# A fused attention and LayerNorm kernel: the first group's q and k projections made together, chunk by chunk

## The chip, the cores and the metric

The kernel runs on the 8 cores of one Trainium2 chip (two dies, cores 0 to 3 and 4 to 7). The 128 graphs are dealt out, 16 to a core, and every core has all weights; no core waits for another. The metric is the device time of the slowest core in microseconds. A core has TensorE (PE, matrix products), VectorE (DVE), ScalarE (ACT), GpSimd (POOL) and SyncE (SP, which here only issues DMAs).

## What is computed

```python
def _L0_gnn_ref(x, mask, Wq, bq, Wk, bk, Wv, bv, Wo, bo):   # x (128, 64, 512), 16 heads of 32
    q = heads(x @ Wq + bq)
    k = heads(x @ Wk + bk)
    v = heads(x @ Wv + bv)
    scores = jnp.einsum('bhqd,bhkd->bhqk', q, k) * scale
    scores = jnp.where(mask[:, None] == 0, -jnp.inf, scores)
    attn = jax.nn.softmax(scores, axis=-1)
    out = jnp.einsum('bhqk,bhkd->bhqd', attn, v)
    out = out.transpose(0, 2, 1, 3).reshape(b, s, D_MODEL)
    return out @ Wo + bo
x = _layernorm(x + _L0_gnn_ref(x, adj, ...), axis=-1)
```

## The kernel before

A core has 1,024 tokens in 8 pairs of graphs (128 tokens each, `p` = 0 to 7), in two groups of four pairs (512 tokens). The 512 features are 4 chunks (`c`) of 128. Each fp32 operand of a projection is split into a rounded high part and a remainder (`x_hi`, `x_lo`, `w_hi`, `w_lo`), and a product is three matmuls, hi·hi, hi·lo and lo·hi, added up in PSUM. ACT makes the high parts (`weight_hi`, `split_hi`), DVE the remainders (`weight_lo`, `split_lo`; POOL for the very first chunk).

PSUM has eight banks: `ps_s` (four, for k of the first group, then the scores) and `ps_rest` (four, handed round among all other jobs by the table `TURNS`; `bank_free` lets a job wait until the bank's last user has been read out). Each engine runs a list written out by hand at the end of its block, in order, with semaphore waits inside the helpers; nothing is reordered by a scheduler.

The start. PE runs four `WARM_UP` matmuls of zeros (line 865) while the first data comes. Then come q of group 0 (`project_first_chunk`, chunk 0 in two halves of 256 tokens, lines 743 to 752; `project_first_q` for chunks 1 to 3, lines 760 to 768, all four output blocks side by side), `value_bias_rows` (line 776: an fp32 matmul of ones with a diagonal of the value bias, which POOL makes in `scores0` and ACT copies to `bv_rows`), k of group 0 (`project_first_k`, one output block at a time, lines 729 to 731), q of group 1 with the scores of pairs between (`score`, line 823), and then k of group 1, `project_v`, `attend` (line 840) and `project_out` (lines 858 to 862), interleaved.

Loads. SP issues nearly all of them in one queue: x chunk 0 in two halves, then x and Wq chunk by chunk, all of Wk, x of group 1, the adjacency, Wv, Wo, the output bias and the residual rows `resid`. ACT's own queue issues Wq chunk 0 and the bias columns (lines 467, 468). Later SP issues `transpose_across` (moves of 32x512 blocks of the probabilities) and the stores.

Behind the scores, for each pair: DVE `mask_scores` and `find_max`, POOL `shift`, ACT `exponential`, DVE `sum_rows`, POOL `divide`, DVE `transpose_blocks`, ACT `copy_diagonal`, SP `transpose_across`, PE `attend`. POOL also runs `add_output_bias` on `resid`, which waits for the residual rows.

## Time and profile before

| | |
|---|---|
| time, median of 3 runs | 118.1 us (118.08, 118.10, 120.42) |
| the profiled execution's own time | 118.43 us |
| its span on the slowest core (core 7) | 116.9 us (all cores 115.3 to 116.9) |
| PE busy | 110.2 us (94%), 1,442 records |
| PE weight loads | 87.8 us (75%) |
| DVE, ACT, POOL busy | 73.6, 57.7, 52.8 us |
| chain that ended last | PE 89%, DMA 3%, issue 2% |
| DMA | 13.32 MB, mean 114 GB/s |

A span is from a core's first instruction to its last; the device time has 1.53 us more around it (118.43 - 116.9). Matmuls are pipelined and their recorded ends overlap, so what one costs is read from the distance between starts, not from its duration. An fp32 matmul (warm-up, value bias) stands in the trace as two records. Rows of the form "x4" are four records merged, first start and summed length.

### The profile page before, as it was taken

The page shows a single profiled execution, that of the slowest core. Times are in us where ns is not written, and L with a number is a line of the kernel's source. Part 1 is how long each engine was busy: PE and PEld are TensorE (multiplying, and loading weights), DVE is VectorE, ACT ScalarE, POOL GpSimd, SP SyncE. Part 2 cuts the span into 40 slices and gives each one's busy share as a digit, 9 for nine tenths or more (in the row PEclk, how much of TensorE's full clock was granted, in tenths as well). Part 3 has the DMA queues.
Part 4 walks back from the last instruction along what each step waited for, and adds up shares of the span by engine and source line. Part 5 has one row for each costly group of instructions (what it writes and reads, how often), then busy time and mean ns, then how long its engine had stood idle before and what let it go on. Part 6 is the DMA issues. An engine that isn't in the chain of part 4 may idle for free.

```text
span 116.9 us, 3327 instructions; the slowest of 8 cores (115.3 to 116.9 us)
## 1 busy us (share of the span) xinstructions
PE 110.2 (94%) x1442; PEld 87.8 (75%) x1442; DVE 73.6 (63%) x103; ACT 57.7 (49%) x88; POOL 52.8 (45%) x61
## 2 busy tenths in 40 slices
PE   7899999999999999999999999999999999999910
PEld 2499887888877888787887788787878878778910
DVE  0426680397538949481985999899898974233551
ACT  4434665998622452536335038533396269334520
POOL 0350000000199999915561391954819972403240
PEclk9999999999999999999999999999999999999998
DMA  2989999998960000123002101104221204540213
GB/s 63 244 237 313 300 295 365 269 231 186 296 257 8 0 0 0 36 61 88 6 0 53 48 6 45 51 0 133 52 50 46 93 19 129 165 147 0 90 48 132
DMA packets 8862, 13.32 MB, mean 114 GB/s; under 512 B 1296, under 2 KB 3600, under 8 KB 8848
## 3 DMA queue, kind: packets, MB, share of 16 engines
q1 hardware_dynamic: 8560, 12.85, 38.1%
q10 hardware_dynamic: 288, 0.27, 0.8%
q8 instruction: 11, 0.18, 0.7%
q14 instruction: 3, 0.02, 0.1%
HBM read 8.92 MB, written 2.10 MB: 94 GB/s over the span
## 4 chain that ended last, share of the span: by engine, by line
PE 89%; DMA 3%; issue 2%; ACT 1%; POOL 1%; POOLq 1%; DVE 0%; DVEq 0%
PE ps_rest L729 14%; PE ps_rest L730 12%; PE ps_rest L731 12%; PE ps_rest L858 6%; PE ps_s L823 6%; PE ps_rest L859 6%; PE ps_rest L862 5%; PE ps_rest L840 5%; PE ps_s L729 3%; PE ps_s L731 3%; PE ps_s L730 3%; DMA x_raw<-in_xT 3%; PE ps_rest L760 2%; PE ps_rest L764 2%; PE ps_rest L768 2%
## 5 line engine op out<-in xcount | busy, mean ns | idle before, releaser
L325 POOL TENSOR_TENSOR resid<-resid,bo_rows 128x512 f32<-128x512 f32 x8 | 10.1, 1288 | 24.2 <-DMA resid<-in_x 24.2
L858 PE MATMUL ps_rest<-wo_hi,oT_hi 128*128 128x512 f32 (+1 forms) x36 | 13.5, 383 | 0.0
L859 PE MATMUL ps_rest<-wo_lo,oT_hi 128*128 128x512 f32 (+1 forms) x36 | 13.0, 368 | 0.0
L729 PE MATMUL ps_rest<-wv_hi,x_hi 128*128 128x512 f32 x32 | 12.8, 400 | 0.0
L730 PE MATMUL ps_rest<-wv_lo,x_hi 128*128 128x512 f32 x32 | 12.5, 390 | 0.0
L731 PE MATMUL ps_rest<-wv_hi,x_lo 128*128 128x512 f32 x32 | 12.5, 389 | 0.0
L446 ACT COPY w_stage<-w_stage 128x1024 f32<-128x1024 f32 x8 | 8.4, 1046 | 7.1 <-DVE w_stage L608 7.1
L316 POOL TENSOR_TENSOR x_raw<-x_raw,row_inv 128x1024 f32<-128x1024 f32 x5 | 9.5, 1906 | 5.2 <-DVE row_inv L599 5.2
L309 POOL TENSOR_TENSOR x_raw<-x_raw,row_max 128x1024 f32<-128x1024 f32 x5 | 9.5, 1905 | 4.3 <-DVE row_max L593 4.3
L452 ACT CAST oT_hi<-ps_rest 128x512 fp32r<-128x512 f32 x8 | 4.7, 588 | 12.2 <-PE ps_rest L840 12.1
L428 ACT ACTIVATE qT<-ps_rest,biases 128x512 f32<-128x512 f32 x8 | 5.3, 691 | 9.7 <-PE ps_rest L731 8.4
L575 DVE TENSOR_TENSOR v_sb<-ps_rest,bv_rows 128x512 f32<-128x512 f32 x8 | 5.4, 681 | 6.9 <-PE ps_rest L731 6.8
L862 PE MATMUL ps_rest<-wo_hi,oT_lo 128*128 128x512 f32 (+1 forms) x36 | 8.8, 366 | 0.0
L464 ACT ACTIVATE resid<-resid,scaled_mean,rstd 128x512 f32<-128x512 f32 x7 | 5.7, 816 | 5.4 <-POOL scaled_mean L346 5.4
L597 DVE TENSOR_REDUCE row_sum<-x_raw 128x16 f32<-128x1024 f32 x5 | 6.1, 1213 | 3.6 <-ACT x_raw L437 3.6
L858 PEld LDWEIGHTS ps_rest<-wo_hi,oT_hi 128*128 128x128 f32 x36 | 6.8, 188 | 1.4
L620 DVE SCALAR_TENSOR_TENSOR resid<-ps_rest,resid 128x512 f32<-128x512 f32 x7 | 4.8, 689 | 4.6 <-PE ps_rest L862 4.6
L316 POOL TENSOR_TENSOR scores<-scores,row_inv 128x1024 f32<-128x1024 f32 x3 | 5.7, 1904 | 4.4 <-DVE row_inv L599 4.4
L840 PEld LDWEIGHTS ps_rest<-w_stage,v_sb 64*32 64x32 f32 x512 | 5.6, 105 | 2.8 <-issue 2.8
L859 PEld LDWEIGHTS ps_rest<-wo_lo,oT_hi 128*128 128x128 f32 x36 | 6.8, 189 | 1.0
L823 PEld LDWEIGHTS ps_s<-kT,qT 32*64 32x64 f32 x512 | 6.2, 130 | 1.8 <-issue 1.4
L608 DVE STREAM_TRANSPOSE w_stage<-x_raw 128x1024 f32<-128x1024 f32 x5 | 6.2, 1238 | 1.9 <-POOL x_raw L316 1.9
(87 smaller groups left out, 266.1 us busy)
## 6 DMA issues: line engine op xcount, KB each, us to landing
resid<-in_x SPq DMA_DIRECT2D x4, 512.0 KB, 13.8
w_stage<-w_stage SPq DMA_DIRECT2D x32, 64.0 KB, 2.0
x_raw<-in_xT SPq DMA_DIRECT2D x7, 256.0 KB, 7.9
out<-resid SPq DMA_DIRECT2D x7, 256.0 KB, 2.1
w_stage<-in_Wk SPq DMA_DIRECT2D x4, 256.0 KB, 8.9
w_stage<-in_Wv SPq DMA_DIRECT2D x4, 256.0 KB, 7.0
x_raw<-in_Wo SPq DMA_DIRECT2D x4, 256.0 KB, 8.0
w_stage<-in_Wq SPq DMA_DIRECT2D x3, 256.0 KB, 7.4
```

The lines of the kernel that those rows point to most:

```text
L309: nc.gpsimd.tensor_tensor(scores[p % SB], scores[p % SB], row_max[:, p % SB, :].unsqueeze(2).to_broadcast([P, HEADS, NODES]), ALU.subtract ...
L316: nc.gpsimd.tensor_tensor(scores[p % SB], scores[p % SB], row_inv[:, p % SB, :].unsqueeze(2).to_broadcast([P, HEADS, NODES]), ALU.mult).th ...
L325: nc.gpsimd.tensor_tensor(resid[:, p, :], resid[:, p, :], bo_rows[:], ALU.add).then_inc(resid_biased, 1)
L446: nc.scalar.copy(probsT[p % 2], blocksT[p % 2]).then_inc(diagonal_ready, 1)
L729: nc.tensor.matmul(dst, l_hi, r_hi, start=c == 0, stop=False)
L730: nc.tensor.matmul(dst, l_hi, r_lo, start=False, stop=False)
L731: return nc.tensor.matmul(dst, l_lo, r_hi, start=False, stop=c == CH - 1)
L823: last = nc.tensor.matmul(ps_s[b * NODES:(b + 1) * NODES, r, c * NODES:(c + 1) * NODES], qT[rows, p // GP, c, batch_tokens(p, b)], kT[rows ...
L840: last = nc.tensor.matmul(ps_p[attention_banks(p)[b]][r * DH:(r + 1) * DH, c * NODES:(c + 1) * NODES], v_sb[rows, p % VB, h * DH:(h + 1) * ...
L858: nc.tensor.matmul(bank, hi[:, c], w_hi["o"][:, c, cols], start=c == 0, stop=False)
L859: nc.tensor.matmul(bank, hi[:, c], w_lo["o"][:, c, cols], start=False, stop=False)
L862: last = nc.tensor.matmul(bank, lo[:, c], w_hi["o"][:, c, cols], start=False, stop=c == CH - 1)
```

## The change

- **Loads (SP).** Wq chunk 0 moves from ACT's queue to SP's, between the two halves of x chunk 0; Wk is no longer behind all of Wq but goes chunk by chunk with it; the bias columns go behind Wk.
- **PE.** Two warm-up matmuls of 64 columns more. Chunk by chunk, q into the four banks of `ps_rest` and k into the four of `ps_s`; the last chunk of k one output block at a time (`end_first_k`). The value-bias matmul goes. Later jobs are put in another order and `TURNS` with them: `score(2)` and `score(3)` and all k of group 1 come before `attend(0)`.
- **Value bias.** The diagonal (POOL), its matmul (PE) and its copy (ACT) go. A DMA writes the bias column by column into a DRAM row `bv_row` (512 elements of 4 bytes), and a second one spreads the row over 128 partitions, behind a wait on SP.
- **Read-out.** k of group 0 is read by DVE (`first_k_to_sbuf`), no longer by ACT; ACT first makes the high parts of x of group 1 and Wv, then reads q.
- **Order.** The lists of DVE, ACT, POOL and SP follow. On SP, `store(1)` stands ahead of `transpose_across(5)` and `store(2)` ahead of `transpose_across(6)`.

```diff
+            load_first_x(0)
+            load_chunk("q", Wq, 0)
+            load_first_x(1)
+            load_chunk("k", Wk, 0)
             for c in range(1, CH):
                 sp.dma_start(x_raw[:, 0, c, :].rearrange("p (g n) -> p g n", g=HG), xT[:, 0:HG, c, :]
                              ).then_inc(x_first_in[c], 16)
-                sp.dma_start(staged["q"][:, c, :], Wq[c * P:(c + 1) * P, :]).then_inc(w_in["q"][c], 16)
-            load_weight("k", Wk)
+                load_chunk("q", Wq, c)
+                load_chunk("k", Wk, c)
+            sp.dma_start(biases[:], bias_cols).then_inc(biases_in, 16)
...
             load_weight("o", Wo)
+            sp.dma_start(bv_row.rearrange("(c p) -> p c", c=CH), bias_cols[:, 2, :],
+                         allow_slow_non_contiguous=True).then_inc(bv_row_in, 16)
             sp.dma_start(bo_rows[:], bo.partition_broadcast(P)).then_inc(bo_in, 16)
...
+            sp.wait_ge(bv_row_in, 16)
+            sp.dma_start(bv_rows[:], bv_row.partition_broadcast(P)).then_inc(bv_in, 16)
             for i in range(0, 4):
                 transpose_across(i)
...
-            act.dma_start(staged["q"][:, 0, :], Wq[0:P, :]).then_inc(w_in["q"][0], 16)
-            act.dma_start(biases[:], bias_cols).then_inc(biases_in, 16)
...
+            def first_k_to_sbuf(m):
+                if m == 0:
+                    dve.wait_ge(biases_in, 16)
+                dve.wait_ge(qk_done, CH + m + 1)
+                nc.vector.tensor_scalar(kT[:, 0, m, :], ps_s[:, m, :], bk_col[:, m:m + 1], None,
+                                        ALU.add).then_inc(first_k_out, 1)
...
-                pe.wait_ge(qk_out, (p // GP + 1) * QK)
+                if p < GP:
+                    pe.wait_ge(qk_out, CH)
+                    pe.wait_ge(first_k_out, CH)
+                else:
+                    pe.wait_ge(qk_out, out_count("k", 2 * CH - 1))
...
-            for _ in range(WARM_UP):
-                nc.tensor.matmul(ps_p[0][:1, :D // 2], nc.const_aps.tensor(0.0, [P, 1]),
-                                 nc.const_aps.tensor(0.0, [P, D // 2]), start=True, stop=True)
+            for cols in (D // 2,) * WARM_UP + (NODES, NODES):
+                nc.tensor.matmul(ps_p[0][:1, :cols], nc.const_aps.tensor(0.0, [P, 1]),
+                                 nc.const_aps.tensor(0.0, [P, cols]), start=True, stop=True)
             project_first_chunk()
-            for i in range(1, 4):
-                project_first_q(i)
-            value_bias_rows()
-            for i in range(0, 4):
-                project_first_k(i)
+            project_first("k", 0)
+            project_first("q", 1)
+            project_first("k", 1)
+            project_first("q", 2)
+            project_first("k", 2)
+            project_first("q", 3)
+            for i in range(0, 4):
+                end_first_k(i)
```

`project_first(kind, c)` waits for the chunk's `x_hi` and `w_hi`, runs four hi·hi matmuls, waits for `x_lo`, runs four, waits for `w_lo`, runs four. The rows below are the program's instructions in order, a line number (of its own kernel), the tiles and the moving shape.

TensorE from its first instruction, before: warm-up (866), q chunk 0 in two halves (743 to 752), q chunk 1 (760 to 768).

```order
L866 MATMUL ps_rest<-const-float32-0.0 1x256 x4
L743 MATMUL ps_rest<-x_hi,wq_hi 128x256 x4
L747 MATMUL ps_rest<-x_lo,wq_hi 128x256 x4
L752 MATMUL ps_rest<-x_hi,wq_lo 128x256 x4
L743 MATMUL ps_rest<-x_hi,wq_hi 128x256 x4
L747 MATMUL ps_rest<-x_lo,wq_hi 128x256 x4
L752 MATMUL ps_rest<-x_hi,wq_lo 128x256 x4
L760 MATMUL ps_rest<-x_hi,wq_hi 128x512 x4
L764 MATMUL ps_rest<-x_lo,wq_hi 128x512 x4
L768 MATMUL ps_rest<-x_hi,wq_lo 128x512 x4
```

TensorE from the same place, now: warm-up (873), q chunk 0 (772 to 781), k chunk 0 (746 to 757 into `ps_s`), q chunk 1 (the same lines into `ps_rest`).

```order
L873 MATMUL ps_rest<-const-float32-0.0 1x256 x4
L873 MATMUL ps_rest<-const-float32-0.0 1x64 x2
L772 MATMUL ps_rest<-x_hi,wq_hi 128x256 x4
L776 MATMUL ps_rest<-x_lo,wq_hi 128x256 x4
L781 MATMUL ps_rest<-x_hi,wq_lo 128x256 x4
L772 MATMUL ps_rest<-x_hi,wq_hi 128x256 x4
L776 MATMUL ps_rest<-x_lo,wq_hi 128x256 x4
L781 MATMUL ps_rest<-x_hi,wq_lo 128x256 x4
L746 MATMUL ps_s<-x_hi,wk_hi 128x512 x4
L753 MATMUL ps_s<-x_lo,wk_hi 128x512 x4
L757 MATMUL ps_s<-x_hi,wk_lo 128x512 x4
L746 MATMUL ps_rest<-x_hi,wq_hi 128x512 x4
```

Twelve matmuls of k now stand between chunk 0 and chunk 1 of q, and two short warm-ups ahead of chunk 0.

SyncE's first loads, before:

```order
L254 DMA x_raw<-in_xT 128x256 x2
L257 DMA x_raw<-in_xT 128x2x256
L259 DMA w_stage<-in_Wq 128x512
L257 DMA x_raw<-in_xT 128x2x256
L259 DMA w_stage<-in_Wq 128x512
```

and now:

```order
L259 DMA x_raw<-in_xT 128x256
L256 DMA w_stage<-in_Wq 128x512
L259 DMA x_raw<-in_xT 128x256
L256 DMA w_stage<-in_Wk 128x512
L267 DMA x_raw<-in_xT 128x2x256
L256 DMA w_stage<-in_Wq 128x512
L256 DMA w_stage<-in_Wk 128x512
```

Wq chunk 1 was the fourth load of this queue and is now the sixth; Wq chunk 0, which stood on ACT's queue, is the second.

TensorE around `attend(0)`, before: the end of k of group 1 (731), the attention (840), the scores of pair 3 (823), and the next projection.

```order
L729 MATMUL ps_rest<-x_hi,wk_hi 128x512
L730 MATMUL ps_rest<-x_lo,wk_hi 128x512
L731 MATMUL ps_rest<-x_hi,wk_lo 128x512
L840 MATMUL ps_rest<-w_stage,v_sb 32x64 x32
L823 MATMUL ps_s<-kT,qT 64x64 x32
L729 MATMUL ps_rest<-x_hi,wk_hi 128x512
```

and now:

```order
L735 MATMUL ps_rest<-x_hi,wk_hi 128x512
L736 MATMUL ps_rest<-x_lo,wk_hi 128x512
L737 MATMUL ps_rest<-x_hi,wk_lo 128x512
L847 MATMUL ps_rest<-w_stage,v_sb 32x64 x32
L735 MATMUL ps_rest<-wv_hi,x_hi 128x512
L736 MATMUL ps_rest<-wv_lo,x_hi 128x512
```

The scores of pair 3 no longer touch `attend(0)`; they stand earlier by themselves, with projections on both sides. The places where a `score` or an `attend` is followed by a projection were twelve and are thirteen.

## Rows read from the trace of the kernel before

**Rows 1.** The page's busy times, and the list of TensorE's waits
```profile
PE 110.2 (94%) x1442; PEld 87.8 (75%) x1442; DVE 73.6 (63%) x103; ACT 57.7 (49%) x88; POOL 52.8 (45%) x61
...
PE ps_rest L743 <- ACT wq_hi L417: 0.5, 1, 0.5
```

**Rows 2.** Span and mean granted clock of two cores
```profile
core 6: 116.6 us, clock 0.995
core 7: 116.9 us, clock 0.996
```

**Rows 3.** Timeline, core 7, TensorE's start: start, us, operation, count [idle before]
```profile
0.83 3.57 PE L866 MATMUL ps_rest<-const-float32-0.0 128*1 128x256 f32 x8 [0.83 <-PEq L926]
4.94 1.19 PE L743 MATMUL ps_rest<-x_hi,wq_hi 128*128 128x256 f32 x4 [0.54 <-ACT wq_hi L417]
...
9.34 1.00 PE L752 MATMUL ps_rest<-x_hi,wq_lo 128*128 128x256 f32 x4
10.17 0.63 PE L760 MATMUL ps_rest<-x_hi,wq_hi 128*128 128x512 f32 x2
```

**Rows 4.** The same timeline on core 6
```profile
4.44 1.19 PE L743 MATMUL ps_rest<-x_hi,wq_hi 128*128 128x256 f32 x4
...
6.27 0.64 PE L752 MATMUL ps_rest<-x_hi,wq_lo 128*128 128x256 f32 x4
...
7.71 0.64 PE L752 MATMUL ps_rest<-x_hi,wq_lo 128*128 128x256 f32 x4
9.71 1.17 PE L760 MATMUL ps_rest<-x_hi,wq_hi 128*128 128x512 f32 x4 [1.36 <-ACT wq_hi L417]
```

**Rows 5.** The same timeline on core 0
```profile
4.79 1.19 PE L743 MATMUL ps_rest<-x_hi,wq_hi 128*128 128x256 f32 x4 [0.38 <-ACT wq_hi L417]
...
6.33 0.64 PE L752 MATMUL ps_rest<-x_hi,wq_lo 128*128 128x256 f32 x4
```

**Rows 6.** Timeline, core 7: the issue of the first loads
```profile
0.79 0.85 SPq L254 DMA_DIRECT2D x_raw<-in_xT  x2
0.80 0.41 ACTq L467 DMA_DIRECT2D w_stage<-in_Wq  x1
```

**Rows 7.** Timeline, core 7, ScalarE: x chunk 1 and x chunk 2
```profile
5.65 0.62 ACT L412 CAST x_hi<-x_raw 128x512 fp32r<-128x512 f32 x1
...
9.71 0.62 ACT L412 CAST x_hi<-x_raw 128x512 fp32r<-128x512 f32 x1 [0.97 <-DMA x_raw<-in_xT]
```

**Rows 8.** Timeline, core 7, TensorE around the value-bias matmul
```profile
17.44 1.07 PE L768 MATMUL ps_rest<-x_hi,wq_lo 128*128 128x512 f32 x4
18.35 1.02 PE L776 MATMUL ps_s<-scores,const-float32-1.0 128*128 128x512 f32 x2
...
19.43 0.39 PE L730 MATMUL ps_s<-x_lo,wk_hi 128*128 128x512 f32 x1
```

**Rows 9.** Timeline, core 7, TensorE around attention of pair 0
```profile
54.88 0.39 PE L731 MATMUL ps_rest<-x_hi,wk_lo 128*128 128x512 f32 x1
55.20 0.86 PE L840 MATMUL ps_rest<-w_stage,v_sb 64*32 64x64 f32 x64
55.99 0.91 PE L823 MATMUL ps_s<-kT,qT 32*64 32x64 f32 x64
56.83 0.50 PE L729 MATMUL ps_rest<-x_hi,wk_hi 128*128 128x512 f32 x1
57.17 0.40 PE L730 MATMUL ps_rest<-x_lo,wk_hi 128*128 128x512 f32 x1
```

**Rows 10.** Timeline, core 7: GpSimd's bias rows; VectorE's read of a PSUM bank
```profile
31.75 5.02 POOL L325 TENSOR_TENSOR resid<-resid,bo_rows 128x512 f32<-128x512 f32 x4 [24.22 <-DMA resid<-in_x]
...
43.35 0.69 DVE L575 TENSOR_TENSOR v_sb<-ps_rest,bv_rows 128x512 f32<-128x512 f32 x1 [1.64 <-PE ps_rest L731]
```

**Rows 11.** The page's groups: line, operation, count | busy, mean ns | idle before
```profile
L309 POOL TENSOR_TENSOR x_raw<-x_raw,row_max 128x1024 f32<-128x1024 f32 x5 | 9.5, 1905 | 4.3 <-DVE row_max L593 4.3
```

**Rows 12.** DMA issues, the smallest: KB each, us from issue to landing
```profile
biases<-in_bias_cols ACTq DMA_DIRECT2D x1, 6.0 KB, 4.1
```

More of the change, by code:

```diff
@@ L68, in graph_attention_layernorm @@
         biases = sb("biases", [P, 3, CH])
-        bq_col, bk_col, bv_col = (biases[:, i, :] for i in range(3))
+        bq_col, bk_col = (biases[:, i, :] for i in range(2))
         no_edge = sb("no_edge", [P, PAIRS, NODES])
@@ L428, in q_to_sbuf, with k_to_sbuf @@
                 nc.scalar.activation(qT[:, g, m, :], bank[:], ACT.Identity, bias=bq_col[:, m:m + 1]).then_inc(qk_out, 1)
-            def k_to_sbuf(g, m):
-                act.wait_ge(qk_done, QK * g + CH + m + 1)
-                bank = ps_s[:, m, :] if g == 0 else ps_p[bank_of(("k", g * CH + m))][:]
-                nc.scalar.activation(kT[:, g, m, :], bank, ACT.Identity, bias=bk_col[:, m:m + 1]).then_inc(qk_out, 1)
+            def k_to_sbuf(m):
+                act.wait_ge(qk_done, QK + CH + m + 1)
+                bank = ps_p[bank_of(("k", CH + m))]
+                nc.scalar.activation(kT[:, 1, m, :], bank[:], ACT.Identity, bias=bk_col[:, m:m + 1]).then_inc(qk_out, 1)
             def exponential(p):
@@ L731, in split_matmul, with project_first @@
                 return nc.tensor.matmul(dst, l_lo, r_hi, start=False, stop=c == CH - 1)
+            def project_first(kind, c):
+                banks = ps_p if kind == "q" else [ps_s[:, m, :] for m in range(CH)]
+                pe.wait_ge(x_hi_ready, x_hi_count(0, c))
+                pe.wait_ge(w_hi_ready[kind], c + 1)
+                for m in range(CH):
+                    nc.tensor.matmul(banks[m], w_hi[kind][:, c, m * P:(m + 1) * P], x_hi[:, 0, c, :],
+                                     start=c == 0, stop=False)
+                if c == 0:
+                    pe.wait_ge(x_lo_first, 2)
+                else:
+                    pe.wait_ge(x_lo_ready, x_lo_count(0, c))
+                for m in range(CH):
+                    nc.tensor.matmul(banks[m], w_hi[kind][:, c, m * P:(m + 1) * P], x_lo[:, 0, c, :],
+                                     start=False, stop=False)
+                pe.wait_ge(w_lo_ready[kind], c + 1)
+                for m in range(CH):
+                    last = nc.tensor.matmul(banks[m], w_lo[kind][:, c, m * P:(m + 1) * P], x_hi[:, 0, c, :],
+                                            start=False, stop=c == CH - 1)
+                    if c == CH - 1:
+                        last.then_inc(qk_done, 1)
             def project_first_chunk():
@@ L773, in value_bias_rows, with end_first_k @@
[L773 to L788 removed]
+            def end_first_k(m):
+                c, cols = CH - 1, slice(m * P, (m + 1) * P)
+                pe.wait_ge(w_lo_ready["k"], CH)
+                nc.tensor.matmul(ps_s[:, m, :], w_hi["k"][:, c, cols], x_hi[:, 0, c, :], start=False, stop=False)
+                nc.tensor.matmul(ps_s[:, m, :], w_hi["k"][:, c, cols], x_lo[:, 0, c, :], start=False, stop=False)
+                nc.tensor.matmul(ps_s[:, m, :], w_lo["k"][:, c, cols], x_hi[:, 0, c, :], start=False,
+                                 stop=True).then_inc(qk_done, 1)
```

247 lines of the change are left out of this document (104 added, 143 removed), and 8 rows, old and new, of the table TURNS.

## The prediction

> **What bounds the kernel now.** The first view is the busy times: TensorE is busy for 110.2 of 116.9 us, no other engine for more than 73.6 [rows 1]. The second is the list of its waits: once real work has begun it waits for nothing; the one wait on data is 0.5 us, ahead of its first real matmul [rows 1]. So nothing that VectorE, ScalarE, GpSimd or the queues do is worth anything unless TensorE would wait for it; what counts is when TensorE begins, at what clock, and what it has to run.
>
> The third view is the timeline of its start, core by core. On core 7, the slowest, it ends 4 warm-up matmuls, pauses 0.54 us, starts chunk 0 of q at 4.94 and chunk 1 at 10.17: 24 matmuls of 256 columns in 5.23 us, 0.218 each [rows 3]. The granted clock in this stretch's record reads 1.00, but 256 columns in 0.213 us are the 1.2 GHz level. On core 6 the same groups of four go from 6.27 to 7.71 in three steps of 0.48 us, 0.12 a matmul: the 2.4 GHz level [rows 4]. Core 6 is through chunk 0 at 7.71 + 0.48 = 8.19, then waits 1.36 us for Wq chunk 1 and starts chunk 1 at 9.71 [rows 4]. From there every core runs the same matmuls with no wait: span minus start of chunk 1 is 116.9 - 10.17 = 106.7 on core 7 and 116.6 - 9.71 = 106.9 on core 6 [rows 2 to 4]. The time is therefore the latest start of chunk 1 among eight cores, plus 106.8. Two different things set it: a clock that rises late (core 7), or a load that comes late (core 6).
>
> What preceded the rise: core 6 paused too little before 4.44 for the timeline to list it, core 0 paused 0.38 us [rows 4, 5], and both run at the upper level by 6.3. Core 7 paused 0.54 us and rose only at about 10.1 [rows 3].
>
> **The change, part by part.** All sums are made against the profiled execution, 118.43 us; the median shown, 118.1, is 0.3 lower, and I take the same difference off it.
>
> *Start of real work.* Wq chunk 0 is issued behind the first half of x on SP. Two issues take 0.85 us there, so it goes out 0.43 us later than on ACT's queue (0.80) [rows 6]. It no longer shares the DMA engines with the second half of x, though, and 384 KB stand before its landing in place of up to 512 KB. The bounds are 0.4 earlier and 0.45 later; I take no shift, 4.94 on the worst core. The Trainium skill, page "DMA: Bandwidth & Descriptors", section "Issuing engines are not separate DMA queues", says that issuing from a second engine saves sequencer time only; by that alone the start would be 0.43 us later, and the total 0.4 higher. No row here shows the load alone.
>
> *Warm-up.* Four matmuls of 256 columns take 3.57 us less the overlap of the last; their eight records are 0.43 apart, 0.86 a matmul [rows 3]. One of 64 columns is a quarter, 0.21, two are 0.43. They fall into the pause of 0.54 us and leave 0.1: free, if the load isn't earlier. The pause on the slow core becomes shorter than that of core 0, which rose early. If this makes every core rise as cores 0 and 6 did, chunk 0 takes at worst what core 6 took, 8.19 - 4.44 = 3.75 us, instead of 5.23: it ends at 8.7 and not 10.17. **-1.5 us.** Ends: 0 (a core still rises late) and -2.3 (chunk 0 wholly at 0.12 a matmul is 2.9 us).
>
> *Chunk-by-chunk k.* Behind chunk 0 of q stand 84 matmuls of 512 columns in both orders (36 of q, 48 of k), at 0.91 us for four [rows 8]: 19.1 us, unchanged. What changes is which load is needed when. Chunk 1 of q used to need Wq chunk 1 at once; twelve matmuls of k, 2.7 us, now stand between. Wk chunk 0 is the third 256 KB; x chunk 1 was that before and was being used at 5.65 [rows 7], so k can start at 8.7. Wq chunk 1 is now the fifth 256 KB, as x chunk 2 was, which came at 9.71 [rows 7]; with 0.62 for its high part it is ready at 10.3, and wanted at 8.7 + 2.7 = 11.4. Cover 1.1 us. Without the k matmuls between, the cores would wait there and the earlier clock would be worth nothing beyond core 6's 9.71; this is what makes the first term real.
>
> *Value bias.* The fp32 matmul goes. From 18.35 to the second matmul of k at 19.43 are 1.08 us, of which 0.23 belong to the first of k [rows 8]: **-0.85 us.** The diagonal on POOL and the copy on ACT were off the path: 0.
>
> *Order of jobs.* Going into an attention costs 0.32 where a matmul step is 0.23, and coming out of scores 0.34 in place of 0.23 [rows 9]: 0.2 us a place. Where the two touch, one place does for both. Twelve places become thirteen: **+0.2 us.**
>
> *Waits that the new order could bring.* The whole walk, at the durations of before: q and k of group 0 end at 8.7 + 19.1 = 27.8 (before 30.1). the last block of q is done at 27.8 - 2.7 = 25.1, and ACT, behind the high parts of Wv, needs four reads for it; DVE reads each k in 0.69 us, the price of its read of a bank [rows 10], the last at 28.6; `score(0)` is wanted at 30.7. Cover 2 us. `attend(0)` comes at about 56.7: nine jobs of 2.73 us, four scores of 0.84, their places. It needs `v_to_sbuf(0)`, which DVE runs behind `transpose_blocks(1)` and `sum_rows(2)`, which wait for POOL. POOL starts on the residual rows at 31.75 (a matter of bandwidth, so no earlier now), 1.26 us a row [rows 10]; three of them, then three shifts and two divides of 1.9 [rows 11] and two more rows bring `divide(1)` to about 48, and `v_to_sbuf(0)` to 52. Cover 4.6 us. Later the closest are `attend(4)` and the masks ahead of `score(5)`, with 1 to 2 us each. I take 0, with +1 as the upper end.
>
> *The bias row by DMA.* 512 single elements, then a wait on SP with the first `transpose_across` queued behind it. No row has such a transfer. Nearest is the bias load, 6 KB in 128 runs, 4.1 us from issue to landing [rows 12]. The low end is 0 on the queue; the high end is four times 4.1, 16 us. I take 2 to 4 us, since 4.1 is mostly what any load waits at that hour. That delays `resid` behind it and so POOL, within the 4.6 us of cover: 0. The Trainium skill, same page, "Rules for kernel authors" and "Specifications", speaks against this part: a strided last dimension becomes one descriptor per element, and below 512 B the engine reads, modifies and writes. By it the upper end is the likelier one, and the sum would be that of the slower rival below.
>
> Sum: -1.5 - 0.85 + 0.2 = -2.15 us. 118.43 becomes 116.3, the median 118.1 about 116.0.
>
> **Rivals.**
> *A core still rises late.* The pause is not short enough, or Wq chunk 0 lands up to 0.45 later and reopens it. For it: core 0's 0.38 and core 7's 0.54 lie close together, and eight cores must all succeed. Chunk 0 then ends at 10.2 to 10.4, and of the gain 0.85 - 0.2 less 0.1 is left: 117.5.
> *Every core rises before 6.* Then chunk 0 ends by 8.1 and loads limit: chunk 1 of q cannot start before 10.3 to 10.8, against 11.4 above. A further 0.6 to 1 us: 115.3 to 115.5. Against it: core 6 rose at 6.2 with no pause at all.
> *The one queue is late.* Core 6 got Wq chunk 1, the fourth load, only by 9.7 - 0.8. If Wk chunk 0 or Wq chunk 1 comes a microsecond later than reckoned, part of the gain goes: 117.
> *Slower: the element-wise bias transfer.* It holds the queue; `resid` and POOL, or SP itself, delay `attend(0)`. It decides from 4.6 us on; each microsecond more costs one. At 9 us the time is 116.0 + 4.6 = 120.6.
> *Nothing mended.* That the value-bias matmul's 0.85 us is not saved has nothing for it: TensorE runs without a gap there.
>
> **How the numbers follow.** All cores early and no new wait: 0.50, 116.0 (115.6 to 116.5). A core still late: 0.24, 117.5. Loads the limit, faster still: 0.13, 115.4. The one queue late: 0.06, 117. The bias row: 0.07, 120.6. A measurement of this kernel can tell about 2% (2.4 us) from no change, so faster means under 115.7: the third case and a sliver of the first, 0.2. Slower means over 120.5: 0.07. The rest, 0.73, is within 2%. The range runs from 115.4 to 117.7, and leaves out the bias row and the ends of the second and third case.
>
> **What would show it.** Start of the k matmuls into `ps_s` on the slowest core at 8.7 or so, with 0.12 us steps before it; at 10.2 the clock has not been mended. No wait of TensorE before chunk 1 of q. No fp32 records of 512 columns. 0.9 us for each four matmuls up to the first scores at about 30.7. `attend(0)` at 56 to 57 with DMA and POOL done before it. The forecast is wrong if TensorE's waits show `v_sb`, `probsT` or a score bank anywhere, or if the start of real work moves by more than 0.3 us.

## The result, and the profile after

The changed kernel takes **128.5 us** (median of 6 runs, 127.9 to 136.95) against 118.32 us before (6 runs, 118.08 to 120.42): a ratio of 1.0842, 95% interval 1.0817 to 1.0868. It is 8.4% slower. The forecast was about 116.0, with a range of 115.4 to 117.7.

| | before | after |
|---|---|---|
| the profiled execution's own time | 118.43 | 127.9 us |
| its slowest core | core 7, 116.9 | core 4, 126.1 us |
| all cores | 115.3 to 116.9 | 121.7 to 126.1 us |
| PE busy | 110.2 (94%) | 109.4 (87%) |
| chain that ended last: PE, DMA, issue | 89%, 3%, 2% | 59%, 18%, 9% |

TensorE is busy for 0.8 us less, and does nothing for 16.7 us of the span instead of 6.7. The page after, core 4: busy tenths and DMA traffic in 40 slices of 3.15 us, then the chain, then GpSimd's bias rows ([rows 10] before).

```profile
PE   7799999999849005999999999999999999999930
...
PEclk9999999999999965799999999999999999999996
DMA  3889988991924698000222020050323013222014
GB/s 77 232 215 337 314 255 205 229 186 18 36 3 42 195 275 283 27 0 0 54 53 67 23 65 5 8 161 5 83 88 88 25 61 88 66 100 88 26 57 169
...
PE 59%; DMA 18%; issue 9%; SPq 6%; DVE 2%; ACT 2%; POOL 1%; POOLq 0%; DVEq 0%
...
L332 POOL TENSOR_TENSOR resid<-resid,bo_rows 128x512 f32<-128x512 f32 x8 | 10.2, 1284 | 39.6 <-DMA resid<-in_x 39.6
```

Slices 10 to 13 of the GB/s row (28 to 41 us) read 18, 36, 3, 42, with 186 ahead and 195 to 283 behind them: work was queued, yet nearly nothing moved. The DMA row above it reads 1, 9, 2, 4 tenths there, so the engines were in part held by packets, not free. Behind this, in slices 14 and 15, PE reads 0, and slices 15 to 17 have a lower granted clock. The same stretch by windows, core 4 after (stretch, its length, busy time and count of PE, PEld, DVE, ACT and POOL, granted clock, DMA share, GB/s; a packet counts whole in the stretch in which it starts, so a share can pass 1):

```profile
25.00:30.00 5.00, 5.00 (x24) 4.10 (x22) 3.87 (x6) 2.94 (x5) 0.00 (x0) 1.00 1.30 126
30.00:35.00 5.00, 4.12 (x78) 2.95 (x76) 1.81 (x3) 1.85 (x3) 0.00 (x0) 1.00 0.76 34
35.00:40.00 5.00, 3.54 (x76) 2.97 (x76) 4.72 (x6) 1.78 (x3) 0.00 (x0) 1.00 0.40 14
40.00:45.00 5.00, 1.15 (x61) 0.73 (x59) 0.87 (x1) 0.00 (x0) 0.00 (x0) 1.00 0.69 182
45.00:50.00 5.00, 1.31 (x7) 1.09 (x8) 0.00 (x0) 0.00 (x0) 3.15 (x3) 0.51 0.95 295
50.00:55.00 5.00, 5.00 (x19) 3.98 (x19) 1.42 (x3) 1.64 (x2) 5.00 (x4) 0.80 0.08 29
```

and core 7 before:

```profile
25.00:30.00 5.00, 5.00 (x24) 4.14 (x23) 3.95 (x7) 4.52 (x9) 0.00 (x0) 1.00 1.03 194
30.00:35.00 5.00, 5.00 (x83) 3.97 (x82) 1.74 (x3) 1.71 (x3) 3.25 (x3) 1.00 0.77 275
35.00:40.00 5.00, 5.00 (x83) 3.91 (x83) 4.50 (x5) 1.57 (x2) 5.00 (x4) 1.00 0.02 5
```

Before, the DMA engines work through the queue up to 35 us and then rest because it is empty. After, they all but stop at 30 us and do the rest of the work from 40 to 50. What that does to TensorE stands in its list of waits on core 4 after, the answer to [rows 1]:

```profile
PE ps_s L830 <- issue: 7.5, 1, 7.5
PE ps_s L830 <- DVE scores L589: 2.4, 1, 2.4
PE ps_rest L772 <- ACT wq_hi L424: 0.9, 1, 0.9
```

The chain that ended last shows where the 2.4 us come from (start, us, what):

```profile
20.79 13.03 DMA x_raw<-in_Wo
...
33.84 0.63 ACT wo_hi L424
...
34.49 0.04 DVE wo_lo L550
...
35.10 1.23 DVE scores L589
...
36.47 0.91 PE ps_s L830 x48
```

A quarter of Wo, issued at 20.8, lands 13.0 us later; ACT, and then DVE, are stopped at its parts, and DVE's next item, the mask that frees the banks of `score(0)`, comes late for `score(1)`. The 7.5 us are something else, in the timeline of TensorE:

```profile
40.28 0.86 PE L830 MATMUL ps_s<-kT,qT 32*64 32x64 f32 x59
48.69 0.48 PE L830 MATMUL ps_s<-kT,qT 32*64 32x64 f32 x5 [7.54 <-issue]
49.11 0.80 PE L735 MATMUL ps_rest<-x_hi,wq_hi 128*128 128x512 f32 x1
49.70 0.63 PE L736 MATMUL ps_rest<-x_lo,wq_hi 128*128 128x512 f32 x1
```

The stop falls after 59 of the 64 matmuls of `score(2)`: no semaphore stands there. What did come late is a packet of the queue named "q8 instruction", of 16 KB. Before, core 7 has one in the stretch 30 to 40 us, at 36.3; after, core 4 has none from 24 to 43, and the first at 46.3. On all eight cores after, it starts at 43.2 to 46.3, where the eight cores of the kernel before have theirs at 34.9 to 36.4. Traffic of the queues, core 4 after, 24 to 43 us and 43 to 49 us (packets, MB, share of 16 engines):

```profile
q1 hardware_dynamic: 1304, 1.43, 76.5%
...
q1 hardware_dynamic: 936, 1.79, 94.4%
q8 instruction: 1, 0.02, 1.0%
```

So TensorE had used up the instructions it had and waited for the next ones, which come by the same DMA engines. That this is the wait, and not only something late beside it, shows when all cores are set side by side. Each of the eight stops at the same place, ahead of the 344th of its 1,444 matmul records, and goes on 1.2 to 1.6 us after the packet has landed, however long the stop:

| core, after | 0 | 1 | 2 | 3 | 4 | 5 | 6 | 7 |
|---|---|---|---|---|---|---|---|---|
| the packet has landed at, us | 45.7 | 45.4 | 45.0 | 44.1 | 47.3 | 45.6 | 45.7 | 44.5 |
| matmul 344 starts at | 47.0 | 46.8 | 46.4 | 45.6 | 48.7 | 46.9 | 47.0 | 45.9 |
| idle before it | 3.0 | 1.7 | 1.0 | 0.9 | 7.5 | 7.5 | 1.4 | 3.5 |

In e11 and g4 below, which keep the transfer where it is, the distance is 1.1 to 1.6 us on all sixteen cores; in e1, e4, e6 and e10, without single elements written to DRAM, the packet has landed 2.6 to 4.9 us ahead of that matmul on every core, and none stops there.

The Trainium skill, page "Runtime: NRT & Kernel Launch", section "Instruction fetch mechanics", says that a sequencer fetches its next block of 16 KiB by a DMA queue of its own while it runs, at a cost that is mostly hidden. The block's size agrees with the trace; hidden it was before, and is not here.

A third kind of stop stays unexplained. Core 1 after stands still for 2.1 us behind a matmul of 34.2, core 7 for 1.8 us behind one of 34.8, both with "issue" as the releaser, each at another matmul and with no packet of instructions near. Such stops, of 0.7 to 3.0 us, come in e3, e11 and g4 too; no trace of a kernel without the single-element writes has one over 0.6 us behind the start.

Behind core 4's 7.5 us, 512 columns go at 0.43 us, the 1.2 GHz level, from 48.7 until 51.8, then again at 0.23. The sum for core 4: it starts k at 8.39, 0.3 sooner than forecast, so that 116.9 - 2.15 - 0.3 = 114.45 would have been its span; 2.35 + 7.54 of stops and seven matmuls at 0.2 us more make 11.3, and 125.75 stands against 126.1 measured. On the other seven cores the same sum with each one's own stops leaves 2.0 to 4.6 us over, in which the slow matmuls behind the stops are contained (core 7 has about thirteen) and which isn't divided further.

The start also went otherwise than forecast. Core 1 and core 4 after, TensorE, the answer to [rows 3] and [rows 4]:

```profile
6.50 0.71 PE L772 MATMUL ps_rest<-x_hi,wq_hi 128*128 128x256 f32 x4 [2.16 <-ACT wq_hi L424]
7.05 0.96 PE L776 MATMUL ps_rest<-x_lo,wq_hi 128*128 128x256 f32 x4
...
10.93 0.85 PE L746 MATMUL ps_s<-x_hi,wk_hi 128*128 128x512 f32 x3
```

```profile
5.45 0.72 PE L772 MATMUL ps_rest<-x_hi,wq_hi 128*128 128x256 f32 x4 [0.90 <-ACT wq_hi L424]
...
7.91 0.64 PE L781 MATMUL ps_rest<-x_hi,wq_lo 128*128 128x256 f32 x4
8.39 1.09 PE L746 MATMUL ps_s<-x_hi,wk_hi 128*128 128x512 f32 x4
```

Five cores begin k at 8.1 to 9.1, but core 1 at 10.93, core 2 at 10.47 and core 6 at 10.43. Real work starts at 4.59 to 6.50 (before 4.44 to 5.17). That a shorter pause makes the clock rise early doesn't come out of these rows. Core 0 paused 1.02 us and ran chunk 0 at the upper level from its first group of four (0.55 us), core 2 paused 1.00 us and didn't. Nor did it in the kernel before, whose core 5 had the longest pause of all:

```profile
5.17 0.71 PE L743 MATMUL ps_rest<-x_hi,wq_hi 128*128 128x256 f32 x4 [0.77 <-ACT wq_hi L417]
```

Its next group starts 0.55 us later, 0.14 a matmul, while cores 2, 4 and 7, which paused 0.57, 0.52 and 0.54 us, start theirs after 0.99 and go on at the 1.2 GHz level.

One thing is needed to read the ratio above and the runs below: in two of the six executions after, and in most of those below, of the kernel before too, pairs of cores (0-1, 2-3, 4-5, 6-7) or all cores kept a granted clock of 0.81 from some 10 us on to the end (0.262 us for 512 columns instead of 0.227), so the ratio leaves such executions out, and below cores are compared with cores of the same level.

### The profile page after: what moved, and what is told of

The parts are those of the page before. It is cut to its first block, busy times and chain, and to the rows that moved or that the text cites. A ratio compares the mean times of both kernels' runs of the same rounds, so it can differ in the third digit from the quotient of the medians.

```text
span 126.1 us, 3335 instructions; the slowest of 8 cores (121.7 to 126.1 us)
## 1 busy us (share of the span) xinstructions
PE 109.4 (87%) x1444; PEld 86.7 (69%) x1444; DVE 75.5 (60%) x107; ACT 54.5 (43%) x83; POOL 51.0 (40%) x60
## 4 chain that ended last, share of the span: by engine, by line
PE 59%; DMA 18%; issue 9%; SPq 6%; DVE 2%; ACT 2%; POOL 1%; POOLq 0%; DVEq 0%
PE ps_rest L735 12%; PE ps_rest L736 10%; PE ps_rest L737 10%; DMA x_raw<-in_Wo 10%; DMA x_raw<-in_xT 7%; PE ps_rest L865 6%; PE ps_s L830 5%; PE ps_rest L866 5%; PE ps_rest L869 5%; PE ps_rest L847 5%; SPq L256 3%; SPq L267 1%; DVE x_lo L555 1%; DVE scores L589 1%; ACT deviations_sq L462 1%
## 5 line engine op out<-in xcount | busy, mean ns | idle before, releaser
L830 PE MATMUL ps_s<-kT,qT 32*64 32x64 f32 x512 | 7.7, 232 | 10.0 <-issue 7.5
L599 DVE TENSOR_REDUCE row_sum<-scores 128x16 f32<-128x1024 f32 x3 | 3.6, 1217 | 13.7 <-ACT scores L441 13.7
L441 ACT ACTIVATE scores<-scores 128x1024 f32<-128x1024 f32 x3 | 3.2, 1058 | 14.3 <-POOL scores L316 14.3
L735 PE MATMUL ps_rest<-x_hi,wq_hi 128*128 128x512 f32 x16 | 7.2, 449 | 0.0
L869 PEld LDWEIGHTS ps_rest<-wo_hi,oT_lo 128*128 128x128 f32 x36 | 6.4, 189 | 1.1
```

The source lines that it names most:

```text
L735: nc.tensor.matmul(dst, l_hi, r_hi, start=c == 0, stop=False)
L830: last = nc.tensor.matmul(ps_s[b * NODES:(b + 1) * NODES, r, c * NODES:(c + 1) * NODES], qT[rows, p // GP, c, batch_tokens(p, b)], kT[rows ...
L869: last = nc.tensor.matmul(bank, lo[:, c], w_hi["o"][:, c, cols], start=False, stop=c == CH - 1)
```

## The experiments

Theory A: the transfer of 512 single elements to DRAM stops the DMA engines for about 13 us, and the loss follows from that; the late start of some cores comes from Wq chunk 0 on SP's queue. Spans in us, of single cores, all executions of a kernel:

| kernel | executions | at the full level | at 0.81 |
|---|---|---|---|
| before, beside e1 to e12 | 34 | 115.4 to 118.6 | 128.6 to 130.9 |
| changed (first job; e11) | 6; 4 | 120.9 to 126.9 | 131.1 to 136.2 |
| e1, e10: no such transfer | 8 | 114.9 to 117.4 | 127.7 to 130.9 |
| e2: before, with the transfer | 4 | 122.7 to 130.5 | 132.8 to 137.3 (four at 0.85) |
| e3: the transfer later | 4 | 116.0 to 124.3 | 127.1 to 137.3 |
| e4: the elements to SBUF | 4 | 113.8, 116.6 | 127.3 to 128.4 |
| e5: runs of 16 bytes | 6 | 114.5 to 119.8 | 127.0 to 129.5 |
| g4: Wo's parts later | 5 | 124.4 to 127.6 | 129.6 to 136.5 |
| e6, e9, e12: e4, Wq chunk 0 on ACT | 12 | none | 126.8 to 129.7 |
| e7: e6 without the short warm-ups | 10 | 114.0 to 116.4 | 126.8 to 129.7 |
| e8: before, Wq chunk 0 on SP | 4 | 116.3 to 118.7 | none |

### Is it the transfer?

e1 (and e10, the same kernel on another chip) takes the transfer away, with SP's wait for it, and reads another row in its place, so that v gets a wrong bias:

```diff
-            sp.dma_start(bv_row.rearrange("(c p) -> p c", c=CH), bias_cols[:, 2, :],
-                         allow_slow_non_contiguous=True).then_inc(bv_row_in, 16)
...
-            sp.wait_ge(bv_row_in, 16)
-            sp.dma_start(bv_rows[:], bv_row.partition_broadcast(P)).then_inc(bv_in, 16)
+            sp.dma_start(bv_rows[:], bo.partition_broadcast(P)).then_inc(bv_in, 16)
```

> The changed kernel without the transfer that writes the value bias element by element into DRAM; the rows of the value bias are loaded from the output bias instead, so the values of v are shifted, and nothing else differs. Theory A (that transfer holds the DMA engines, and Wo and an instruction fetch behind it): TensorE has no wait behind the first chunks, and the time is that of the start alone: before, plus the later start of k (10.9 against 10.2 us on the worst core), minus 0.85 for the bias matmul, plus 0.2: 118.3 us, within 1 us. Rival B (the new order of jobs makes waits of its own, and the transfer only adds to them): over 121 us, with waits of TensorE at the scores. Rival C (the lower granted clock is the cause and not the effect): the granted clock stays under 0.98 and the time over 123.

> The changed kernel without the element-wise transfer, once more for the same reason. Single cores at the undisturbed clock had spans of 114.9 to 117.4 us in its first runs. Theory A: 117.0 to 118.9 us for the slowest core, no change from before within 1%, no wait of TensorE behind the first chunks. Rival B (the new order costs by itself): over 121.

e2 puts the transfer alone into the kernel before, behind Wo; nobody reads what it writes:

```diff
             load_weight("o", Wo)
+            sp.dma_start(bv_row.rearrange("(c p) -> p c", c=CH), bias_cols[:, 2, :],
+                         allow_slow_non_contiguous=True).then_inc(bv_row_in, 16)
```

> The kernel before, with the element-wise transfer of the value bias into a DRAM row issued behind Wo, as in the changed kernel; nobody reads that row, and SP waits for it only at the very end. Theory A: the DMA engines stand still for some 10 us at 26 to 40 us, Wo or the residual rows or an instruction fetch come late, TensorE stops: 123 to 128 us. Rival B (the new order is what costs): no more than 119.5, as this kernel has the old order. Rival D (the wait on SP ahead of the probabilities' moves is what costs, not the transfer): 118.3, no change.

Measured: e1 130.94 us and e10 131.93 us, the kernel before 130.97 and 131.87 beside them; the six full-level core spans of e1 are 114.9 to 117.4, those of the changed kernel 120.9 to 126.9. TensorE's waits in e1 are those of the start, and nothing else (core 7):

```profile
PE ps_rest L767 <- ACT wq_hi L419: 1.7, 1, 1.7
PE ps_rest L868 <- PEq L931: 0.8, 1, 0.8
```

e2 took 138.27 us against 130.97. A core of e2 at the full level, core 0, by windows:

```profile
20.00:25.00 5.00, 5.00 (x24) 4.11 (x23) 2.73 (x5) 5.00 (x10) 0.00 (x0) 1.00 1.25 331
25.00:30.00 5.00, 5.00 (x24) 4.15 (x23) 2.19 (x4) 1.60 (x3) 0.00 (x0) 1.00 0.97 71
30.00:35.00 5.00, 3.00 (x14) 2.15 (x12) 1.56 (x3) 2.33 (x4) 0.00 (x0) 1.00 0.40 23
35.00:40.00 5.00, 0.29 (x20) 0.29 (x27) 1.21 (x2) 2.17 (x4) 0.00 (x0) 0.71 0.86 80
```

and the longest wait of TensorE on its core 1:

```profile
PE ps_s L829 <- ACT kT L439: 7.7, 1, 7.7
```

and the transfer itself on its core 6 (KB, us from issue to landing):

```profile
bv_row<-in_bias_cols SPq DMA_DIRECT2D x1, 2.0 KB, 21.3
```

The same hole in the GB/s, in the old kernel, by one added transfer that nobody reads: full-level cores are 7 to 12 us longer at both ends of their spread. Here the wait is one for ACT, which stood behind Wo in its list, and k of the first group behind it. The transfer takes 17.0 to 22.8 us on the eight cores. Taken away, the loss goes; added alone, it comes, without SP's wait ahead of the moves of the probabilities. In both directions the cause is this one transfer.

e11 is the changed kernel unaltered, on a chip of these experiments:

> The changed kernel, unaltered, beside the kernel before on one more chip. Theory A (the single-element transfer stops the DMA engines for some 13 us around 27 to 40 us after the start, which holds Wo, the next instructions of TensorE and resid): the DMA engines are nearly still for 10 us or more there, TensorE has one or two stops that sum to 3 to 10 us, and cores of one clock are 6 to 9 us longer than cores of the kernel before of the same clock: 121 to 126 us at the full clock, 134 to 138 at the lower. Rival B (the run of 128.5 us was its chip's own): the spans are within 2 us of those before at the same clock.

136.97 us against 131.39. At 0.81 its cores are 131.1 to 136.2 (median 133.2) against 128.6 to 130.9 (median 129.5) of the kernel before, and its two full-level cores 123.0 and 125.5. Rival B falls, but at the lower level the loss is some 4 us and not the 6 to 9 expected. The stops of TensorE behind the start sum to 2.4 to 4.3 us on each core here, less than on core 4 in the first job; that every core loses the same by them is not so.

### What about the transfer: its place, its readers, its form?

e3 moves it behind the residual rows, nothing else:

> The changed kernel with the element-wise transfer to DRAM issued behind the residual rows, just ahead of SP's wait for it. Theory A (it holds the DMA engines for some 10 to 15 us whatever stands around it): Wo is in time and the scores of pairs 1 and 2 don't wait; the DMA engines stand still from about 36 to 50, so the moves of the probabilities of pair 0, queued behind the wait, and an instruction fetch come late, and TensorE waits there: 121 to 127 us. Rival B (the harm came only through Wo, which ACT and VectorE wait for ahead of the scores): no wait of TensorE, 118.5 us.

138.79 us against 131.48 (ratio 1.0465, interval 1.019 to 1.074, so not surely over 2%). Its cores reach from the spans of a kernel without harm up to 137.3. The transfer now falls in a time when Wo and the residual rows are in. Packets of the load queue take 3.9 us at most, on six cores 2.2, but the one of instructions that falls there takes 1.8 to 5.3 us on seven cores, where in the kernel before it took 0.9 to 1.3. Core 2, the slowest, SP's wait and then TensorE's:

```profile
SPq L291 <- DMA bv_row<-in_bias_cols: 20.9, 1, 20.9
```

```profile
PE ps_s L830 <- issue: 4.1, 2, 2.2
```

SP waits 15.5 to 21.5 us on all eight cores, and no wait of TensorE is for the probabilities behind it. TensorE's stops are of the third kind: on core 2 at 40.2 and 42.9 us, ahead of matmuls 230 and 245, on the other cores elsewhere, and they don't end 1.1 to 1.6 us behind the instruction packet. What holds TensorE there isn't shown. Two cores of eight have no stop of TensorE behind the start, and end at 127.9 and 129.0; the slowest at 137.2. A move thins the loss out and doesn't end it.

g4 leaves the transfer where it is and puts Wo's parts later in the lists of ACT and DVE, so that neither engine waits for Wo ahead of scores and reads of q:

```diff
-            for i in range(0, 4):
-                weight_hi("o", i)
             q_to_sbuf(1, 0)
...
             copy_diagonal(0)
+            for i in range(0, 4):
+                weight_hi("o", i)
             k_to_sbuf(0)
```

> The changed kernel with its element-wise transfer, but ACT and VectorE make the parts of Wo only behind the first masks and exponentials, so that the late Wo holds neither up. If the harm comes through those two in-order lists (A-lists): the waits at the scores of pairs 1 and 2 go and the time falls to 119 to 121. If it comes mainly through what else stands behind the transfer, an instruction fetch of TensorE and the residual rows that POOL waits for (A-rest): 124 us or more, with a stop of TensorE between two matmuls of one score.

136.75 us, the changed kernel 136.97 on this chip. The stops of 29 to 39 us, which seven cores of the changed kernel had in its first trace (1.8 to 3.5 us apiece), are left on two cores (1.5 and 0.4 us), but seven have one of 1.7 to 4.1 us ahead of matmul 344, 1.2 to 1.5 us behind the landing of the instruction packet. Only core 4, whose packet lands first, at 43.0, has none there. So a wait taken away ahead of that matmul is paid at it: the lists delay TensorE, but aren't what sets the time.

e5 writes the same 2 KB in 128 runs of 16 bytes, so that v's biases are exchanged among columns; e4 writes the 512 single elements to a row of SBUF, from there 2 KB in one run to DRAM, and spreads them as before:

```diff
-            sp.dma_start(bv_row.rearrange("(c p) -> p c", c=CH), bias_cols[:, 2, :],
-                         allow_slow_non_contiguous=True).then_inc(bv_row_in, 16)
+            sp.dma_start(bv_row.rearrange("(p c) -> p c", c=CH), bias_cols[:, 2, :]).then_inc(bv_row_in, 16)
```

```diff
+            for c in range(CH):
+                sp.dma_start(bv_line[0:1, c * P:(c + 1) * P], bias_cols[:, 2, c:c + 1].rearrange("p o -> o p"),
+                             allow_slow_non_contiguous=True).then_inc(bv_line_in, 16)
...
+            sp.wait_ge(bv_line_in, 16 * CH)
+            sp.dma_start(bv_row.unsqueeze(0), bv_line[0:1, :]).then_inc(bv_row_in, 16)
```

> The changed kernel with the transfer written as 128 runs of 16 bytes in place of 512 elements of 4, so the bias row has its values in another order. If the cost goes with the number of writes (A3), the hold is a quarter of that in the changed kernel, some 3 us, and most of it is covered: 118 to 121 us. If any short write to DRAM at this place makes the hold, whatever their number (A4): 125 us or more.

> The changed kernel with the 512 elements written into one SBUF row (four transfers, one for each chunk of 128), and that row then stored to DRAM in one piece of 2 KB and spread over the partitions as in the changed kernel. If writing single elements to DRAM is what is slow (theory A1): the DMA gap goes, time as without the transfer, 118 to 119 us. If the number of 4-byte elements is what is slow, wherever they go (A2): as the changed kernel, 126 to 129 us.

e5 130.52 us, e4 129.86 us, the kernel before 130.97 beside them. The small DMAs of e5, then of e4 (KB each, us from issue to landing):

```profile
bv_row<-in_bias_cols SPq DMA_DIRECT2D x1, 2.0 KB, 8.7
```

```profile
bv_line<-in_bias_cols SPq DMA_DIRECT2D x4, 0.5 KB, 6.0
```

and the stretch of the hole in e4, core 4:

```profile
25.00:30.00 5.00, 5.00 (x21) 4.17 (x20) 1.90 (x3) 3.52 (x7) 0.00 (x0) 0.81 1.02 261
30.00:35.00 5.00, 5.00 (x81) 3.95 (x80) 4.96 (x6) 1.66 (x3) 3.44 (x3) 0.81 0.79 290
```

In e4 there is no hole and no stop. In e5 a short one is left, here on core 4:

```profile
28.00:30.00 2.00, 2.00 (x9) 1.70 (x8) 1.72 (x3) 2.00 (x5) 0.00 (x0) 0.81 0.42 8
```

Six other cores read 8 to 81 GB/s in those two microseconds, and the eighth 36 in the next two; the two before and behind read 72 to 308. So a quarter of the writes gives a hold of some 2 to 4 us in place of 13, and it is covered, as A3 expected; TensorE has no stop over 0.6 us behind the start. A small cost isn't excluded, as e5's full-level cores are 114.5 to 119.8. 512 single elements do no harm into SBUF, though e4 also splits them into four transfers. What stops the engines is single elements written to DRAM; all eight cores do it at once in every run here, and one alone was not tried. The changed kernel's first trace has 15 to 31 packets of over 3 us on each core, the longest 7.4 us; e5 has up to 13, the longest 4.6; that of the kernel before has none over 2.4 us. What inside the memory holds them stays open.

### The start

e6 is e4 with Wq chunk 0 on ACT's own queue, as before the change; e7 is e6 without the two short warm-ups; e8 is the kernel before with Wq chunk 0 between the halves of x on SP.

```diff
             load_first_x(0)
-            load_chunk("q", Wq, 0)
             load_first_x(1)
...
+            act.dma_start(staged["q"][:, 0, :], Wq[0:P, :]).then_inc(w_in["q"][0], 16)
             first_hi(0)
```

> The changed kernel with the value bias gathered in an SBUF row (no single elements written to DRAM) and with the load of Wq chunk 0 issued on ACT's queue again, beside the first half of x. Theory A (the start of real work was lost to the one queue: 4.6 to 6.5 us in the changed kernel, 4.4 to 5.2 before): real work starts by 5.2 on all cores, k of chunk 0 starts by 9 on the slowest, and the forecast that was made for the whole change holds for this one: 116 to 116.5 us at the undisturbed clock. Rival B (the late start came from the larger number of loads in flight, not from the queue): start up to 6.5 and 118 us, as with the load on SP.

> The kernel of the run before this one, less the two warm-up matmuls of 64 columns. If they are what bridges the pause (A), some core of the eight rises only at 9 to 10 us and the slowest core's k starts at 10 or later: 117.3 us, 1.2 more than with them. If the pause makes no difference (B), no core rises later than with them: the same time within 0.3.

> The kernel before, with one edit: Wq chunk 0 is loaded on SP between the halves of x chunk 0, as in the changed kernel, and not on ACT. Theory A (one queue makes the second load wait): real work starts at 4.6 to 6.5 us instead of 4.4 to 5.2, and chunk 1 of q at up to 11: 119 us, 0.7 to 1 us over the kernel before. Rival B (no effect of the queue): 118.1 to 118.3.

e6: real work starts at 4.61 to 5.23 and k at 7.67 to 8.60 on all eight cores. 129.86 us against 131.48 of the kernel before on its chip, ratio 0.9866 (0.9841 to 0.9891): less, but under the 2% that are told from no change. Over all traces the latest start of real work goes with the queue: 5.61 to 6.50 us in the nine with Wq chunk 0 on SP, 5.10 to 5.58 in the six with it on ACT.

e7: 131.25 us. Two cores rise late; core 1:

```profile
5.21 1.19 PE L777 MATMUL ps_rest<-x_hi,wq_hi 128*128 128x256 f32 x4 [0.87 <-ACT wq_hi L428]
...
8.76 0.64 PE L781 MATMUL ps_rest<-x_lo,wq_hi 128*128 128x256 f32 x4
...
9.71 1.09 PE L751 MATMUL ps_s<-x_hi,wk_hi 128*128 128x512 f32 x4
```

The other six begin k by 8.64; these two at 9.71 and 9.60, and their spans are 129.3 and 129.0 against 127.2 to 128.1. 131.25 - 129.86: the two short matmuls are worth 1.4 us in the time. A core span over 128.8 stands in nine of its ten executions, and in one of the twelve of e6, e9 and e12. But it isn't the length of the pause: core 2 paused 1.50 us and core 0 0.83, and both ran at the upper level from the first group on, while core 4 paused 0.77 and didn't. Why more warm-up helps stays open.

e8: 120.18 us (120.13 to 120.40), all cores at the full level; the one execution of the kernel before with all cores there took 118.9 us on that chip. (The median of the kernel before beside it is 131.48, so in this job e8 was the fastest kernel in the median; it owes that to the level alone.) Real work starts at 4.34 to 5.67, and chunk 1 at up to 10.36. Its core 7:

```profile
6.98 0.64 PE L753 MATMUL ps_rest<-x_hi,wq_lo 128*128 128x256 f32 x4
9.89 1.64 PE L761 MATMUL ps_rest<-x_hi,wq_hi 128*128 128x512 f32 x4 [2.27 <-ACT wq_hi L419]
11.32 1.91 PE L765 MATMUL ps_rest<-x_lo,wq_hi 128*128 128x512 f32 x4
```

It is through chunk 0 early, waits 2.27 us for Wq chunk 1 and then runs at the 1.2 GHz level until 14.3 (granted clock 0.59 and 0.56 in the stretches 10 to 12 and 12 to 14 us). Four other cores wait 1.40 to 1.96 us at the same place and keep the clock. So an early rise without work behind it is given back in waiting, and on one core in the clock too.

### Is there a better kernel?

e9 and e12 are e6 again, on another chip, e12 beside the changed kernel and the kernel before (the name of e12 says a fourth chip; it was the third, that of e9):

> The kernel with the value bias gathered in an SBUF row and Wq chunk 0 on ACT's queue, once more, since all cores of its first runs had a lower granted clock. Its first trace has k of chunk 0 starting at 8.6 us on the latest core, against 10.17 before, so at the undisturbed clock: 118.1 - 1.6 - 0.65 = 115.9, within 0.6. If the waits of the new order only showed at the full clock (rival B), 117.5 or more, with waits of TensorE.

> As e9, beside the changed kernel and the kernel before on this chip. Theory A: first k matmul at 7.6 to 8.7 us on every core, no stop of TensorE over 0.6 us; at the full clock a span of 113.5 to 115.5 us, 1 to 2.5 us under that of the kernel before, and at the lower clock 127.1 to 128.2 against 128.7 to 130.7. Rival L (the evenly early start is itself what the lower clock follows): all its cores are at the lower clock in every execution here too, also where those of the kernel before are not, so that it is no faster in the median. Rival C (which clock a core keeps has nothing to do with the kernel): as many of its cores are at the lower clock as of the kernel before.

129.98 us against 131.87, and 129.89 against 131.39; in the second the changed kernel took 136.97. At 0.81, cores of e6, e9 and e12 are 126.8 to 128.2 in 11 of 12 executions (129.7 once), of the kernel before 128.6 to 130.9; in the median 127.7 against 129.5, and whole executions are 1.5 to 1.9 us shorter. But all 96 of their core spans are at 0.81, on both chips, while the kernel before had 4 of 27 executions beside them with every core at the full level, of 118.4 to 118.9 us. So e6 beats the changed kernel by 7 us and the kernel before where both have the lower level; that it beats it at the full level isn't shown, as it was never seen there. Of the rivals of e12 this speaks for L and against C (12 of the 56 core spans of the kernel before are at 0.81 there, and 32 of e12's 32). The nearest thing to a measurement at the full level is e7, with 14 such core spans: five of 114.0 to 114.6, nine of 115.8 to 116.4.

## Why the prediction was wrong

**The step that failed: the bias row by DMA.** "I take 2 to 4 us ... That delays `resid` behind it and so POOL, within the 4.6 us of cover: 0." Two things in it were wrong. The size: the biases' 4.1 us [rows 12] is 6 KB in 128 runs of 48 bytes, a load into SBUF, at an hour when loads wait anyway; it says nothing on 4-byte writes to DRAM. The transfer took 17.0 to 22.8 us in e2, over the forecast's high end of 16 too, and the hole was about 13 us. And what it delays: the step let it hold what is queued behind it. The runs showed that it holds what was issued ahead of it (Wo at 20.8, the transfer at 22.1) and what stands in no list of the program, TensorE's instructions. `resid` did come late, 15.1 us (POOL's bias rows at 46.85, before at 31.75 [rows 10]), but on core 4 TensorE had by then lost its 9.9 us in `score(1)` and `score(2)`. The two rules of the Trainium skill cited there (page "DMA: Bandwidth & Descriptors", section "Rules for kernel authors", one descriptor an element, and section "Specifications", less than 512 B being read, changed and written) pointed the right way; e5, with a quarter of the writes and about a quarter of the hold, agrees with the first; e4 does so only in part, for 512 descriptors did no harm into SBUF.

**The slower rival** named the transfer and the sign, but its place (`resid`, POOL, SP ahead of `attend(0)`), its size (120.6; its own rule gives 120.4) and its chance (0.07) were wrong. By that rule of one microsecond for each beyond 4.6, the 13 us would have been 124.4: still 4 short, as the path was another.

**Start of real work.** "I take no shift, 4.94 on the worst core": it was 6.50, beyond the upper bound of 0.45 later. The bound counted the time to issue; what counts is when the load lands, and behind the half of x on one queue it landed at 3.68 to 5.93 (before 3.87 to 4.49). e8 shows the direction alone and e6 its cure. The rule of the Trainium skill cited there (page "DMA: Bandwidth & Descriptors", section "Issuing engines are not separate DMA queues"), that a second issuing engine saves only sequencer time, gave 0.43. e8's worst core started 0.5 later than the worst of before, which agrees with it; the changed kernel's started 1.3 later, and the other seven traces with that load on SP 0.4 to 1.0, so here it is mostly more than that time.

**Warm-up.** "-1.5": right in size, once the load comes. e6 and e7 differ by 1.4 us, and e6, e9 and e12 have k at 8.6 or sooner on 24 of 24 cores (forecast 8.7). The mechanism isn't borne out: the forecast read it from cores 6, 0 and 7, where a longer pause went with a later rise, and left out core 5, which paused 0.77 us and ran at the upper level at once. That the size came out is in part luck. In the changed kernel itself it failed on cores 2 and 6, which rose at 9.9 and 9.5, and on core 1, which fell back: the pauses there were 1.0 to 2.2 us, not 0.1. The rival "a core still rises late" took place too, beneath the larger loss.

**Chunk-by-chunk k** held: four matmuls at 0.91 us, no wait for a chunk of q or k on core 4; cores 3 and 5, early through chunk 0, waited 0.5 and 0.4 us for Wk chunk 0. e8 shows its worth: without k's matmuls five cores met Wq chunk 1 and lost 1.4 to 2.3 us. **Value bias** and **order of jobs** held: no fp32 record of 512 columns, and the stops aside core 4 comes out within 0.35 us of the sum (the other seven weren't closed so far, as said above). **Waits that the new order could bring**: none over 0.6 us behind the start in e4, e6, e9 and e12; 0 was right for the order itself at the lower level, which all these traces have and at which the other engines have more time. At the full level only spans speak for it (e4's 113.8, e7's 114.0 to 114.6), and no trace.

The parts of the sum, -2.15, are thus those of a kernel without the transfer and with the first Wq on its own queue, and there 1.5 to 1.9 us were measured (e6, e9, e12), all at the lower level.

## What to carry to other kernels

A small transfer is judged by how many separate writes it makes and where to, and by everything in flight beside it, not by what is queued behind it: loads issued earlier and the engines' own instructions share the same 16 DMA engines. A row that must be turned can go element by element into SBUF and from there in one run to DRAM; that cost nothing that could be measured here. A stop of TensorE in the middle of like matmuls, at the same one on every core, is worth setting beside the landing of the instruction packet. The very first operand is worth its own queue, and an early clock is worth something only if there is work to keep it.
